# A four-layer graph network on one core: products with features stationary and the adjacency moving, and layer 1 within one turn

## The chip, the cores and the metric

The kernel runs on one core of one Trainium2 chip. The core has five engines with queues of their own: TensorE (PE; PEld is its weight load), VectorE (DVE), ScalarE (ACT), GpSimd (POOL) and SyncE (SP). They work in order and wait for each other on semaphores. The metric is the device time of one execution in microseconds.

## The reference

There are 16 graphs (batches) of 1024 nodes with 64 features. `adj` is a random 0/1 matrix with about 4 neighbours a row. Four layers follow each other, each of the form `x = x + layer(relu(layernorm(x)))`:

```
L0: relu(D0 (A+I) D0 (h @ K))                               one product with the adjacency
L1: g = D1 (A+I) D1;  concat(h, g h, g g h, g g g h) @ W.T + b   three products in a row
L2: drop some neighbours of nodes with over 10; per feature the weighted sum of the
    0.25, 0.5 and 0.75 quantiles over the neighbours left and the node; (h + agg) -> two-layer MLP
L3: A @ (h @ W3) + b3                                       one product
```

D0 and D1 are diagonal matrices made of the row sums. float32 results are wanted, so the kernel splits each float32 operand of a product into three bf16 parts whose sum is exact enough.

## The kernel before

A graph's 1024 nodes are 8 tiles of 128 rows. The work of a graph is spread over several turns of one loop, unrolled at build time: in turn i, graph n = i+1 has its adjacency loaded and cast, b = i goes through layer 0 and the first part of layer 1, p = i-1 through the end of layer 1, the neighbour lists and the start of the gather, c = i-2 through the sorting of the gathered rows, and d = i-3 through the MLP's end and layer 3. There are 20 turns. The order on each engine is written out by hand (the loops over `turns` at L325 for SP, L424 POOL, L488 ACT, L750 PE, L1229 DVE), and nothing reorders it.

**The product** (`product`, L587 to L598): for each of 8 output tiles, each of 8 blocks of the adjacency and each of the three bf16 parts, a 128x128 block of the transposed adjacency is loaded as weights and 64 feature columns are moved through it: 192 matmuls. The diagonal blocks come from `loop_diag`, where A+I is formed by the DVE (`add_loops`, L1096). Layer 0 and layer 3 first multiply by their weights (`node_linear`, L580). Layer 1 multiplies h at once by all four weight blocks (L815), ACT scales and stores the result (`layer1_parts`, L467), and each `propagate` (L1216) adds the next block.

**The neighbour lists.** PE builds for each tile a row of keys (`row_keys`, L658), the DVE takes the 8 largest (`row_list`, L1159), and `row_numbers` (L1163) turns them into row numbers and releases the gather. It stands in graph p's turn on the DVE.

**The gather** (L392 to L422, on POOL): 72 indirect DMAs for a graph, each of 128 rows of 64 floats, from the table in HBM to which SP has stored the normed features h2. Two semaphores (LANES = 2) alternate between them, and before each even one POOL waits until the last one on its semaphore has landed:

```
                    if issued[0] % LANES == 0:
                        at_least(pool, one, (issued[0] // LANES) * 16)
```

**The sort** (`sort_1` to `sort_6`, `merge_first`, `merge_rest`, then `wide_sum`, `narrow_weighing`, `narrow_sum`) is done by the DVE on the gathered rows. Ahead of `sort_1(c)` the DVE waits for all 72 gathers of graph c (L1280). In a turn this stands right behind `row_numbers(p)` with p = c+1: between the release of a graph's gather and the wait for it lies one whole turn of the DVE.

`slow_v` and `slow_pe` hold a branch that only runs when more than 128 nodes of a graph have long lists; this input doesn't take it.

## Time and profile before

| what | value |
|---|---|
| median of 3 runs (lowest, highest) | 2492.29 us (2474.55, 2503.77) |
| the profiled execution's own time | 2465.37 us |
| its span, first to last instruction | 2463.5 us |
| mean granted TensorE clock | 0.705 |
| PE busy, DVE busy, POOL busy, ACT busy | 62%, 68%, 55%, 19% |
| issues of the gather (L403) | 1152, mean 1159 ns |

The busy shares are means over the span. The chain that ended last is followed back from the last instruction; a busy engine need not be on it. The busy time of a gather's issue is POOL's; the rows move after it.

### The profile page before, as it was taken

What the parts mean: (1) busy time and instruction counts of PE and PEld (TensorE: products, weight loads), DVE (VectorE), ACT (ScalarE), POOL (GpSimd) and SP (SyncE); (2) the same over time, 40 slices, a digit from 0 to 9 for tenths busy, and PEclk for the clock granted to TensorE, in tenths of its full rate; (3) what the DMA queues carried; (4) which work ended last, traced back from release to release, by engine and by line L of the source; (5) the groups of instructions that cost most, each with busy time, mean ns of one, the idle gap of its engine ahead of it and who ended that gap; (6) DMA issues with size and microseconds to landing.
All of it is one profiled execution on the core that took longest, in us unless ns stands there. A gap on an engine that the chain in (4) does not pass through costs nothing.

```text
span 2463.5 us, 48127 instructions
## 1 busy us (share of the span) xinstructions
PE 1519.5 (62%) x20741; PEld 1193.8 (48%) x20741; DVE 1664.1 (68%) x2491; ACT 469.8 (19%) x868; POOL 1345.4 (55%) x1190
## 2 busy tenths in 40 slices
PE   2666567575676767566765756667675767664404
PEld 2555346464554646455554545446554545544303
DVE  1544777869477686948777695777868586867444
ACT  3230221203022120302122030211213130110000
POOL 1036665656646665655566565564656556666630
PEclk9776767676686667677686867767776777766555
DMA  3232232313123231313223131231323131211110
GB/s 98 70 80 30 44 71 31 86 23 94 22 42 70 32 87 22 94 21 68 46 41 77 22 94 21 51 66 27 87 29 90 24 76 21 27 21 27 20 16 5
DMA packets 106544, 121.61 MB, mean 49 GB/s; under 512 B 71326, under 2 KB 71454, under 8 KB 106270
## 3 DMA queue, kind: packets, MB, share of 16 engines
q0 software_dynamic: 36864, 37.82, 13.4%
q1 hardware_dynamic: 69406, 79.95, 10.8%
q8 instruction: 194, 3.18, 0.5%
q14 instruction: 80, 0.66, 0.1%
HBM read 109.23 MB, written 8.45 MB: 48 GB/s over the span
## 4 chain that ended last, share of the span: by engine, by line
DVE 31%; DMA 24%; PE 18%; issue 12%; POOL 6%; another core or an unknown queue 5%; ACT 3%; DVEq 1%; POOLq 0%; ACTq 0%; SPq 0%
DMA slots<-h_rows,row_no 23%; PE ps_prod L596 7%; POOL slots L403 6%; DVE slots L972 4%; PE ps_misc L583 3%; DVE lists L1160 2%; DVE slots L971 2%; PE ps_misc L815 2%; PE ps_tr L575 1%; DVE slots L980 1%; PE ps_misc L768 1%; ACT h_t L439 1%; DVE slots L1052 1%; DVE xc L952 1%
## 5 line engine op out<-in xcount | busy, mean ns | idle before, releaser
L403 POOL DMA_INDIRECT slots<-h_rows,row_no x1152 | 1334.9, 1159 | 1024.3 <-DMA slots<-h_rows,row_no 535.6
L596 PE MATMUL ps_prod<-mid,adj_t 128*128 128x64 bf16 x3584 | 484.1, 212 | 39.2 <-issue 38.4
L596 PE MATMUL ps_prod<-low,adj_t 128*128 128x64 bf16 x3584 | 482.7, 211 | 39.1 <-issue 38.1
L596 PEld LDWEIGHTS ps_prod<-mid,adj_t 128*128 128x128 bf16 x3584 | 379.6, 110 | 57.2 <-issue 56.1
L596 PEld LDWEIGHTS ps_prod<-low,adj_t 128*128 128x128 bf16 x3584 | 379.4, 110 | 44.8 <-issue 44.0
L596 PE MATMUL ps_prod<-y,adj_t 128*128 128x64 bf16 x2688 | 346.9, 207 | 24.8 <-issue 24.0
L596 PEld LDWEIGHTS ps_prod<-y,adj_t 128*128 128x128 bf16 x2688 | 275.6, 107 | 34.2 <-issue 33.0
L1160 DVE MAX8 lists<-ps_key 128x8 f16<-128x1024 f32 x128 | 157.8, 1233 | 58.5 <-PE ps_key L667 30.8
L575 PE MATMUL ps_tr<-ident_f,h 128*64 128x128 f32 x256 | 59.5, 413 | 212.5 <-DVEq L1317 184.6
L439 ACT ACTIVATE adj_t<-ps_tr 128x1024 bf16<-128x1024 f16 x128 | 122.6, 1025 | 265.1 <-PE ps_tr L564 264.5
L815 PE MATMUL ps_misc<-w_l_sb,h_t 65*128 65x256 f32 x256 | 132.8, 673 | 61.5 <-ACT g_l L473 49.6
L439 ACT ACTIVATE h_t<-ps_tr 64x512 f32<-64x512 f32 x128 | 72.6, 586 | 513.6 <-PE ps_tr L575 474.6
L460 ACT ACTIVATE adj_n<-adj_f 128x1024 f16<-128x1024 f32 x128 | 134.6, 1053 | 147.2 <-PE ps_key L631 92.6
L971 DVE TENSOR_TENSOR slots<-slots 128x1280 f32<-128x1280 f32 (+2 forms) x80 | 151.4, 1892 | 8.0 <-DVE select L1108 0.5
L1218 DVE TENSOR_TENSOR y<-ps_prod,scales 128x512 f32<-128x512 f32 x32 | 22.1, 692 | 198.7 <-remote 124.9
L972 DVE TENSOR_TENSOR slots<-slots 128x1280 f32<-128x1280 f32 (+2 forms) x80 | 150.8, 1885 | 0.0
L575 PEld LDWEIGHTS ps_tr<-ident_f,h 128*64 128x64 f32 x256 | 40.9, 170 | 221.9 <-issue 215.1
L596 PE MATMUL ps_prod<-g_l,adj_t 128*128 128x64 bf16 x896 | 138.7, 224 | 12.6 <-issue 12.3
L453 ACT ACTIVATE stat<-stat,eps_col 128x8 f32<-128x8 f32 x64 | 19.2, 299 | 608.8 <-DVEq L955 423.9
L583 PE MATMUL ps_misc<-w_l_sb,h_t 64*128 64x64 f32 x512 | 99.8, 373 | 53.4 <-ACT h_t L439 53.4
L815 PEld LDWEIGHTS ps_misc<-w_l_sb,h_t 65*128 65x128 f32 x256 | 75.1, 324 | 114.9 <-ACT g_l L473 83.4
L583 PEld LDWEIGHTS ps_misc<-w_l_sb,h_t 64*128 64x128 f32 x512 | 94.3, 281 | 65.2 <-ACT h_t L439 65.2
(211 smaller groups left out, 3630.9 us busy)
## 6 DMA issues: line engine op xcount, KB each, us to landing
adj_f<-in_adj SPq DMA_DIRECT2D x128, 512.0 KB
slots<-h_rows,row_no POOLq DMA_INDIRECT x1152
x<-in_x SPq DMA_DIRECT2D x16, 256.0 KB
h_rows<-h SPq DMA_DIRECT2D x16, 256.0 KB
out<-x SPq DMA_DIRECT2D x16, 256.0 KB
y<-in_L_gnn_W SPq DMA_DIRECT2D x1, 64.0 KB
w_sb<-in_L_gnn_W SPq DMA_DIRECT2D x2, 32.0 KB
h_rows<-zeros SPq DMA_DIRECT2D x2, 32.0 KB, 1.5
```

Of the source, the lines that this page charges most:

```text
L403: pool.indirect_dma_start(out=slots[:, slot_of(par, s), t * C:(t + 1) * C], out_offset=None, in_=table[par][:, :], in_offset=bass.Indirect ...
L439: act.activation(dst, view, ACT.Copy, scale=scale).then_inc(tr_free, 1)
L460: act.activation(adj_n[:, t * N:(t + 1) * N], adj_f[:, k % RING, :], ACT.Copy, accum_out=deg[:, t:t + 1]).then_inc(cast_done, 1)
L575: last = nc.tensor.transpose(tr_bank(f"{name}.{i}", g)[0:C, t * P:(t + 1) * P], src[:, tt * C:(tt + 1) * C], ident_f[:, :])
L583: last = nc.tensor.matmul(ps_misc[:, t * C:(t + 1) * C], h_t[0:C, t * P:(t + 1) * P], w_sb[:, :], start=True, stop=True)
L596: last = nc.tensor.matmul(ps_prod[:, t * C:(t + 1) * C], block_t, part(j), start=(j == 0 and k == 0), stop=(j == T - 1 and k == 2))
L768: last = nc.tensor.matmul(ps_misc[:, t * C:(t + 1) * C], hid_t[:, t * P:(t + 1) * P], w2_sb[:, :], start=False, stop=(t == T - 1))
L815: last = nc.tensor.matmul(ps_misc[:, t * 4 * C:(t + 1) * 4 * C], h_t[:, tt * P:(tt + 1) * P], w_l1_sb[:, :], start=True, stop=True)
L952: step(v.scalar_tensor_tensor(tiles(xc), over_c(s_sum), -1.0 / C, tiles(src), ALU.mult, ALU.add))
L971: st.done(v.tensor_tensor(low_to, first, second, ALU.min))
L972: step(v.tensor_tensor(high_to, first, second, ALU.max))
L1160: step(v.max(out=lists[:, t * SLOTS:(t + 1) * SLOTS], in_=read_key(f"row{t}", g)))
```

## The change

Products swap their operands. The features, now laid out as value and rest side by side (`y_mid`, `z_mid`, 128 columns in bf16: top and middle part), are the weights, and 512 columns of the transposed adjacency move through them; the third part is a second matmul of 64 output rows. The result comes out turned (features on partitions) in a `ps_tr` bank, ACT copies it to `columns_t`, and a float32 matmul with the layer's weights (or with `both_ident`, which adds the two parts) turns it back. Layer 0 and layer 3 so apply their weights behind the product, not ahead. In layer 1 the weights' blocks are summed into the bank ahead of the product (`own_weights`), and the loop I is added by `loop_rows`. `g_l1`, `loop_diag`, `layer1_parts`, `add_loops`, `own_part` and `layer1_in` go.

The roles become n = i+1, b = i, c = i-1, d = i-2 in 19 turns. All of layer 1, the neighbour lists, `row_numbers` and the gather's release now belong to graph b; the sort, the MLP and layer 3's product to c = b-1; d only has its result added and stored. `adj_t`, `select_t` and `h2` have two buffers in place of three.

```diff
-                      for role, ahead in (("n", 1), ("b", 0), ("p", -1), ("c", -2), ("d", -3))})
+                      for role, ahead in (("n", 1), ("b", 0), ("c", -1), ("d", -2))})
...
             for turn in turns:
-                if turn["p"] is not None:
-                    gather(turn["p"])
+                if turn["b"] is not None:
+                    gather(turn["b"])
...
+            def own_weights(name, g, part):
+                for i in range(2):
+                    tr_turn(f"{name}.{i}", g)
+                    nc.tensor.matmul(tr_bank(f"{name}.{i}", g)[:, :], w_l1_sb[:, part, :],
+                                     h1_t[:, i * HALF:(i + 1) * HALF], start=True, stop=False)
+
+            def turned_half(name, g, i, pair_of, low_of, begun=False, loops=False):
+                dst = tr_bank(f"{name}.{i}", g)
+                if i == 0:
+                    pe.wait_ge(parts_ready, PARTS[name, g] + 1)
+                tr_turn(f"{name}.{i}", g)
+                settle(pe)
+                for j in range(T):
+                    cols = slice(j * N + i * HALF, j * N + (i + 1) * HALF)
+                    if j > 0:
+                        nc.tensor.matmul(dst[0:C, :], low_of[:, j * C:(j + 1) * C], adj_t[g % 2][:, cols],
+                                         start=False, stop=False)
+                    last = nc.tensor.matmul(dst[:, :], top_halves(pair_of)[:, j, :], adj_t[g % 2][:, cols],
+                                            start=(j == 0 and not begun), stop=(j == T - 1))
...
+            def turned_back(name, columns, g, weights, start):
+                for i in range(2):
+                    pe.wait_ge(tr_free, TR[f"{columns}.{i}", g] + 1)
+                    for t in range(i * (T // 2), (i + 1) * (T // 2)):
+                        last = nc.tensor.matmul(ps_prod[:, t * C:(t + 1) * C], columns_t[:, t * P:(t + 1) * P],
+                                                weights[:, :], start=start, stop=(start or t == T - 1))
                 last.then_inc(prod_full, 1)
...
+            def loop_rows(name, g):
+                prod_turn(name, g)
+                nc.tensor.matmul(ps_prod[:, :], ident_f[:, :], y, start=True, stop=False)
```

The new order on PE, for graphs b and c:

```diff
+                b, c = [turn[role] for role in "bc"]
+                if b is not None:
+                    place_of(b)
+                    transpose_adjacency(b)
+                    pe.wait_ge(tr_free, TR[f"adj{T - 1}", b] + 1)
+                    for i in range(2):
+                        turned_half("h0", b, i, y_mid, low, loops=True)
+                    prod_turn("lin0", b)
+                    turned_back("lin0", "h0", b, w_l0_sb, True)
+                    pe.wait_ge(select_ready, b + 1)
+                    compact(b)
...
+                    transpose_features("h1", b, lambda t: h_rows[:, t, :], C + 1)
...
+                    own_weights("v1", b, DEPTH - 1)
+                    for i in range(2):
+                        turned_half("v1", b, i, y_mid, low, begun=True)
+                    loop_rows("v1", b)
+                    turned_back("v1", "v1", b, both_ident, False)
+                if c is not None:
+                    spread_wide(c)
+                if b is not None:
+                    own_weights("v2", b, DEPTH - 2)
+                    for i in range(2):
+                        turned_half("v2", b, i, y_mid, low, begun=True)
+                    loop_rows("v2", b)
+                    turned_back("v2", "v2", b, both_ident, False)
+                if c is not None:
+                    transpose_features("agg", c, lambda t: agg[:, t, :], C)
+                if b is not None:
+                    own_weights("v3", b, DEPTH - 3)
+                if c is not None:
+                    hidden_rows(c, 0)
+                if b is not None:
+                    turned_half("v3", b, 0, y_mid, low, begun=True)
+                if c is not None:
+                    hidden_rows(c, 1)
+                if b is not None:
+                    turned_half("v3", b, 1, y_mid, low, begun=True)
+                    loop_rows("v3", b)
+                    pe.wait_ge(dropped_ready, b + 1)
+                    row_keys(b, 0)
+                    turned_back("v3", "v3", b, both_ident, False)
+                    row_keys(b, 1)
+                    cross_drops(b)
+                    row_keys(b, 2)
+                    count_over(b)
+                if c is not None:
+                    mlp_rows(c)
+                if b is not None:
+                    row_keys(b, 3)
+                    row_keys(b, 4)
+                if c is not None:
+                    for i in range(2):
+                        turned_half("h3", c, i, z_mid, low_z)
+                if b is not None:
+                    row_keys(b, 5)
+                    row_keys(b, 6)
...
+                    turned_back("lin3", "h3", c, w_l3_sb, False)
+                if b is not None:
+                    row_keys(b, 7)
```

The new order on the DVE, whole:

```diff
+                if c is not None:
+                    weights(c)
+                if b is not None:
+                    select_wide(b)
                 if d is not None:
+                    add_layer3(d)
                 if c is not None:
                     for one in gathered[c % 2]:
                         dve.wait_ge(one, (c // 2 + 1) * GATHERS // LANES * 16)
                     dve.wait_ge(h2_in_slot, c + 1)
                     sort_1(c)
+                    st.wait()
+                    sort_2(c)
+                    sort_3(c)
+                if b is not None:
+                    layer0_out(b)
+                    norm_stats(x[b % 4], y)
+                if c is not None:
+                    sort_4(c)
+                if b is not None:
+                    norm_apply("norm1", b, h_rows[:, :, 0:C], s_root)
+                    dve.sem_inc(feat_ready, 1)
+                    wide_keys(b)
+                if c is not None:
+                    sort_5(c)
+                    sort_6(c)
                     slow_v(c)
                     st.wait()
                     merge_first(c)
                 if b is not None:
+                    propagate(b, "lin1")
                 if c is not None:
                     merge_rest(c)
                     wide_sum(c)
+                if n is not None:
+                    degrees(n)
+                if b is not None:
+                    propagate(b, "v1")
+                if c is not None:
                     narrow_weighing(c)
                     narrow_sum(c)
+                    aggregate(c)
+                if b is not None:
+                    propagate(b, "v2")
+                    widest(listed[:, :], key_w[:, :], key_left)
+                    wide_drops(b)
+                row_lists(0, 2)
+                if b is not None:
+                    layer1_out(b)
+                    wide_lists(b)
+                row_lists(2, 3)
+                if b is not None:
+                    flag_crowds(b)
+                if c is not None:
+                    add_mlp(c)
+                    norm_stats(x[c % 4], z)
+                row_lists(3, 4)
+                if c is not None:
+                    norm_apply("norm3", c, z)
+                    split(z_mid, low_z)
+                if b is not None:
+                    norm_stats(x[b % 4], tiles(h2[b % 2]))
+                row_lists(4, 5)
+                if b is not None:
+                    norm_apply("norm2", b, tiles(h2[b % 2]))
+                    dve.sem_inc(h2_ready, 1)
+                row_lists(5, 6)
                 if n is not None:
+                    dve.wait_ge(x_loaded, (n + 1) * 16)
+                    norm_stats(x[n % 4], y)
+                row_lists(6, 7)
+                if n is not None:
+                    norm_apply("norm0", n, y, d0[n % 2])
+                    split(y_mid, low)
+                row_lists(7, 8)
+                if b is not None:
+                    row_numbers(b)
```

On SP, x is loaded ahead of a turn's first two adjacency tiles, and h2 is stored at the end of a turn. On ACT, the copies of the turned halves take the place of `layer1_parts` and `feature_rows`.

## Rows read from the trace of the kernel before

**Rows 1.** The page: busy time, share of the span and instructions of each engine.

```profile
PE 1519.5 (62%) x20741; PEld 1193.8 (48%) x20741; DVE 1664.1 (68%) x2491; ACT 469.8 (19%) x868; POOL 1345.4 (55%) x1190
```

**Rows 2.** The page: chain that ended last, shares of the span by line.

```profile
DMA slots<-h_rows,row_no 23%; PE ps_prod L596 7%; POOL slots L403 6%; DVE slots L972 4%; PE ps_misc L583 3%; DVE lists L1160 2%; DVE slots L971 2%; PE ps_misc L815 2%; PE ps_tr L575 1%; DVE slots L980 1%; PE ps_misc L768 1%; ACT h_t L439 1%; DVE slots L1052 1%; DVE xc L952 1%
```

**Rows 3.** One line's instructions, L1165: duration min/median/max, first and last start.

```profile
L1165 DVE TENSOR_SCALAR row_no<-row_no_f x16: 203/204/205, 146.5 to 2248.0; 128x81 int32<-128x81 f32 x16
```

**Rows 4.** Timeline, POOL: first and last issue of the eighth gather, start of the last gather.

```profile
1127.86 3.02 POOL L403 DMA_INDIRECT slots<-h_rows,row_no  x1 [12.76 <-DVEq L1166]
...
1263.21 1.16 POOL L403 DMA_INDIRECT slots<-h_rows,row_no  x1 [0.30 <-issue]
...
2249.06 3.03 POOL L403 DMA_INDIRECT slots<-h_rows,row_no  x1 [6.26 <-DVEq L1166]
```

**Rows 5.** Timeline, POOL: end of the last gather, 14 pairs from first to second row.

```profile
2327.96 0.94 POOL L403 DMA_INDIRECT slots<-h_rows,row_no  x1 [0.49 <-DMA slots<-h_rows,row_no]
...
2370.73 0.94 POOL L403 DMA_INDIRECT slots<-h_rows,row_no  x1 [1.77 <-DMA slots<-h_rows,row_no]
2371.97 0.94 POOL L403 DMA_INDIRECT slots<-h_rows,row_no  x1 [0.31 <-issue]
```

**Rows 6.** Windows: length, busy time by engine, granted clock, DMA share, GB/s.

```profile
1127.20:1267.30 140.10, 92.34 (x1309) 73.56 (x1305) 103.89 (x155) 29.19 (x54) 83.23 (x72) 0.71 0.28 54
2345.00:2372.00 27.00, 0.00 (x0) 0.00 (x0) 0.00 (x0) 0.00 (x0) 14.72 (x17) 0.50 0.21 20
```

**Rows 7.** Timeline, DVE: a sort behind its row numbers; the last sort; the last addition.

```profile
1127.24 2.82 DVE L979 TENSOR_TENSOR slots<-slots 128x2560 f32<-128x2560 f32 x1 [0.25 <-DVE row_no L1165]
...
2375.93 2.83 DVE L979 TENSOR_TENSOR slots<-slots 128x2560 f32<-128x2560 f32 x1 [48.67 <-DMA slots<-h_rows,row_no]
...
2459.64 0.69 DVE L1288 TENSOR_TENSOR x<-x,ps_prod 128x512 f32<-128x512 f32 x1 [8.71 <-PE ps_prod L795]
```

**Rows 8.** Timeline, DVE: the four longest waits between 1127.2 and 1267.3 us.

```profile
1205.18 0.69 DVE L1218 TENSOR_TENSOR y<-ps_prod,scales 128x512 f32<-128x512 f32 x1 [9.41 <-PE ps_prod L596]
...
1229.20 0.69 DVE L1251 TENSOR_TENSOR z<-ps_misc,mask 128x512 f32<-128x512 f32 x1 [3.76 <-PE ps_misc L768]
...
1244.31 0.69 DVE L1225 TENSOR_TENSOR y<-ps_prod,scales 128x512 f32<-128x512 f32 x1 [8.91 <-remote]
...
1256.93 1.23 DVE L1160 MAX8 lists<-ps_key 128x8 f16<-128x1024 f32 x1 [3.06 <-issue]
```

**Rows 9.** Timeline, DVE: from the weights to the next sort; selection; merge, weighing, end.

```profile
1133.77 0.17 DVE L1169 TENSOR_SCALAR scale<-wide 128x8 f32<-128x8 bf16 x1 [0.25 <-DVE x L1288]
...
1137.19 2.83 DVE L971 TENSOR_TENSOR slots<-slots 128x2560 f32<-128x2560 f32 x1
...
1143.10 1.22 DVE L1108 TENSOR_TENSOR select<-places,place 128x1024 bf16<-128x1024 f16 x1
...
1170.40 0.43 DVE L971 TENSOR_TENSOR xc<-merged 128x256 f32<-128x256 f32 x1
...
1178.91 4.03 DVE L1052 TENSOR_TENSOR slots<-slots,weight 128x1536 f32<-128x1536 f32 x3
...
1186.93 0.69 DVE L1209 TENSOR_TENSOR mid<-g_l 128x512 f32<-128x512 f32 x1
```

**Rows 10.** Timeline, PE: prices of matmuls of kinds that the change adds.

```profile
1145.58 3.73 PE L627 MATMUL ps_key<-adj_n,select 128*128 128x512 f16 x16
...
1251.29 3.67 PE L583 MATMUL ps_misc<-w_l_sb,h_t 64*128 64x64 f32 x16 [3.24 <-ACT h_t L439]
1254.89 1.03 PE L663 MATMUL ps_key<-select_t,dropped 128*128 128x512 bf16 x2
...
2429.52 2.07 PE L684 MATMUL ps_misc<-h_t,w_sb 64*128 64x512 f32 x2 [0.78 <-ACT merged L485]
```

**Rows 11.** Windows: stretches on the DVE's critical work, at half and at full clock.

```profile
1167.00:1187.00 20.00, 11.57 (x48) 7.22 (x48) 18.79 (x32) 8.77 (x24) 11.50 (x10) 0.50 0.45 121
...
1208.40:1216.80 8.40, 7.78 (x212) 6.99 (x212) 7.36 (x23) 0.94 (x2) 4.47 (x4) 1.00 0.20 20
```

More of the change, by code:

```diff
@@ L325, in _ @@
             for turn in turns:
-                n, p, d = [turn[role] for role in "npd"]
+                n, b, d = [turn[role] for role in "nbd"]
                 if n is not None:
+                    load_x(n)
                     load_adjacency(n, range(RING))
@@ L488, in _ @@
             for turn in turns:
-                n, b, p, c, d = [turn[role] for role in "nbpcd"]
+                n, b, c = [turn[role] for role in "nbc"]
                 def casts(first, last):
@@ new lines, in mlp_rows @@
+            def mlp_rows(g):
+                misc_turn("mlp", g)
+                nc.tensor.matmul(ps_misc[:, :], ones[0:3, :],
+                                 bias_rows[:, 0, :].unsqueeze(1).to_broadcast([3, T, C]), start=True, stop=False)
+                for t in range(T):
+                    last = nc.tensor.matmul(ps_misc[:, t * C:(t + 1) * C], hid_t[:, t * P:(t + 1) * P],
+                                            w2_sb[:, :], start=False, stop=(t == T - 1))
+                last.then_inc(misc_full, 1)
@@ L1065, in narrow_sum @@
                 one, two, three, last = [wires(par, s, 1, 1, F_COLS)[:, 0, :] for s in (2, 3, 4, 15)]
-                st.done(v.tensor_tensor(agg[:, :], one, two, ALU.add))
+                st.done(v.tensor_tensor(agg, tiles(one), tiles(two), ALU.add))
                 step(v.tensor_tensor(three, three, last, ALU.add))
-                step(v.tensor_tensor(agg[:, :], agg[:, :], three, ALU.add))
+                step(v.tensor_tensor(agg, agg, tiles(three), ALU.add))
                 dve.sem_inc(slots_read, 1)
@@ L1206, in layer1_in @@
-            def layer1_in(g):
-                dve.wait_ge(misc_free, MISC[f"lin1.{T // 2 - 1}", g] + 1)
-                src = g_l1[:, :, DEPTH * C:(DEPTH + 1) * C]
-                step(v.tensor_tensor(tiles(mid), src, g_top_halves(DEPTH), ALU.subtract))
-                step(v.tensor_tensor(low[:, :], mid[:, :], all_top_halves(mid[:, :]), ALU.subtract))
-                dve.sem_inc(parts_ready, 1)
-            def own_part(g):
-                step(v.tensor_tensor(tiles(x[g % 4]), tiles(x[g % 4]), g_l1[:, :, 0:C], ALU.add))
@@ new lines, in propagate, with layer1_out @@
+            def propagate(g, name):
+                dve.wait_ge(prod_full, PROD[name, g] + 1)
+                step(v.tensor_tensor(y, by_tile(ps_prod), over_c(d1_sq[g % 2]), ALU.mult))
+                dve.sem_inc(prod_free, 1)
+                split(y_mid, low)
+            def layer1_out(g):
+                dve.wait_ge(prod_full, PROD["v3", g] + 1)
+                step(v.tensor_tensor(y, by_tile(ps_prod), over_c(d1[g % 2]), ALU.mult))
+                dve.sem_inc(prod_free, 1)
+                step(v.tensor_tensor(tiles(x[g % 4]), tiles(x[g % 4]), y, ALU.add))
@@ new lines, in add_layer3, with aggregate @@
+            def add_layer3(g):
+                dve.wait_ge(prod_full, PROD["lin3", g] + 1)
+                step(v.tensor_tensor(x[g % 4][:, :], x[g % 4][:, :], ps_prod[:, :], ALU.add))
+                dve.sem_inc(prod_free, 1)
+                dve.sem_inc(result_ready, 1)
+            def aggregate(g):
+                step(v.tensor_tensor(agg, agg, tiles(h2[g % 2]), ALU.add))
+                dve.wait_ge(misc_full, MISC["spread", g] + 1)
+                step(v.tensor_tensor(agg, agg, by_tile(ps_misc), ALU.add))
+                dve.sem_inc(misc_free, 1)
+                dve.sem_inc(feat_ready, 1)
@@ L1229, in _, with add_mlp @@
+            def add_mlp(g):
+                dve.wait_ge(misc_full, MISC["mlp", g] + 1)
+                step(v.tensor_tensor(z, by_tile(ps_misc), over_c(mask[:, g, :]), ALU.mult))
+                dve.sem_inc(misc_free, 1)
+                step(v.tensor_tensor(tiles(x[g % 4]), tiles(x[g % 4]), z, ALU.add))
             for turn in turns:
-                n, b, p, c, d = [turn[role] for role in "nbpcd"]
+                n, b, c, d = [turn[role] for role in "nbcd"]
                 st.restart()
```

449 lines of the change are left out of this document (144 added, 305 removed).

## Prediction

> **What bounds the kernel now.** I first read the page's busy shares: no engine is above 68% [rows 1], so the time is made of something other than one engine's work. The chain of waits that ended last [rows 2] puts its largest share, 23%, on the gather's transfers. The row numbers of the 16 graphs start from 146.5 to 2248.0 us [rows 3], so one turn takes (2248.0 - 146.5) / 15 = **140.1 us**. From the last row numbers to the last sort there are 2375.9 - 2248.0 = 127.9 us, and from there to the end 2463.5 - 2375.9 = 87.6 us [rows 3, 7]. So 146.5 + 15 x 140.1 + 127.9 + 87.6 = 2463.5, the whole span.
>
> A turn holds two things side by side. One is a gather: the eighth one issues from 1127.9 to 1264.4, 136.5 us [rows 4]. The other is the DVE, which works 103.9 of 140.1 us [rows 6]; its four longest waits in that turn, on PE, sum to 25.1 us [rows 8], and I count 27 with the short ones. Its own way through a turn, gaps between instructions included, is thus 140.1 - 27 = 113 us. The two fit beside each other only because a graph's rows are wanted one turn after their release: the sort at 1127.24 starts 0.25 us behind the next graph's row numbers and finds its rows there [rows 7].
>
> Why is a gather so long? POOL generates one issue in 0.94 us, then each pair waits for a transfer. At the end of the last gather 14 pairs take 2370.7 - 2328.0 = 42.8 us, 3.06 us a pair [rows 5], part of it in a window in which PE, DVE and ACT do nothing at all [rows 6]. So it is the landing of the transfers that sets the pace, and idle engines don't speed it up beyond this.
>
> **The central step: the distance between release and use.** In the new order `row_numbers(b)` is the last thing in the DVE's turn. The next turn begins with `weights(c)`, `select_wide`, `add_layer3` and then the wait for the gather of c, which is the graph just released. Everything behind that wait, sorts, layer 1, key rows, row numbers, is in order on the DVE and must end before POOL may begin the next gather. Gather and DVE chain were parallel; now they are a loop in series. A turn costs the gather plus the chain.
>
> **The gather, exposed.** Lower bound 36 x 3.06 = 110 us. Upper bound, the last gather before: 2372.9 - 2249.1 = 123.8 us, whose first issue took 3.03 us beside the DVE's sorts [rows 4, 5]; now the DVE is idle then, and only x and three adjacency tiles load at its start. I take 118, add 1.1 for the start of POOL and 3.0 from the last issue's end to the sort [rows 3, 4, 5, 7]: **122 us**, between 114 and 128. The Trainium skill (DMA: Bandwidth & Descriptors, Anatomy of one DMA) gives some 2.0 us plus bytes over bandwidth for a DMA of this path; with 0.94 us of generation that is about 3.0 us a pair, an estimate that would make the gather 109 and the total some 130 us less than mine.
>
> **The DVE's chain.** Off the 113 us: beside the gather now lie the weights, 3.4 us, the selection, 1.5, and layer 3's addition, 0.8 [rows 8, 9], in sum 5.8. Gone are the loop diagonals, `own_part`, the two additions of `g_l1`, and the scaling ahead of layer 0's product, about 5 instructions of 0.7 us; one such is added for "lin1", and two tiny ones: net 3.4. **104 us** stay.
>
> **TensorE in that chain.** The swap does not make the product cheaper. 16 matmuls of 512 columns take 3.73 us [rows 10], so 32 take 7.5, at full clock. The old product with its 192 matmuls lies within an 8.4 us window at full clock [rows 11]. At half clock two such matmuls take 1.03 us [rows 10], so 32 take 15 to 16. New behind each product: a copy by ACT (0.6 us), the loop rows (float32, 512 columns, 1.1 to 2.07 us) and the turning back, 8 tiles like the 3.67 us of L583 [rows 10]. A link from parts ready to result is about 14 us at full clock and 23 at half, where it was 9 to 13. Cover by the DVE between links: merges and wide sum 8.5 us, weighing and sum 8.0 plus the aggregate's 1.6 [rows 9], then `widest` and `wide_drops`, 9. Walking through the order of both engines from the sort on, I get these waits on PE at full clock in the products: 4.4 us before "v1", 3.7 before "v2", 8.5 before key row 0 (agg's turning, own weights, two hidden halves and a whole product lie ahead of it on PE), 3.0 before row 1, 2.7 for the MLP, 5.4 for key row 5 behind layer 3's product, sum **28**. The same walk with everything at half clock gives **65**. PE is nearly idle during the gather: place, transposes, layer 0 and compact are some 40 us of it, the rest is empty. Its clock was 0.50 where it was sparsely used (1167 to 1187 us) and in the empty window, and 1.00 in a dense product [rows 6, 11]. I take **40**: nearer to the full clock, since the new products are dense, with the start cold. The Trainium skill (TensorE: Matmul & The Clock Gate, What's actually happening) has sustained activity release the half clock and idleness restore it; by it alone the products run at 2.4 GHz and the total would be some 180 us less.
>
> Layer 0's product, the adjacency's transposes and compact are hidden beside the 122 us of the gather; they took PE well under 60 us. ACT loses the `g_l1` copies and gains the halves' copies; SP's moved transfers and POOL's few setup operations lie beside the adjacency loads; the buffers cut from three to two are free by then. I cost these at nothing; without the gather as cover, the 40 us of PE would come onto the chain.
>
> **The sum.** Turn: 122 + 104 + 40 = **266 us**, against 140.1. The first row numbers come later than 146.5: no gather lies ahead of them, but the three links of layer 1 are longer and layer 0 comes behind the transposes; bounds 0 and 50 us more, I take 25: 172. The end changes from 87.6 to about 92, by layer 3's longer link. Total 172 + 15 x 266 + 122 + 92 = **4376 us**, of one profiled execution whose own time was 2 us over its span before. The runs shown had a median 1% above it, within the terms' uncertainty: 4380.
>
> **The rivals.** (a) Half clock all through the chain: 122 + 104 + 65 = 291 a turn, 172 + 15 x 291 + 214 = 4750; with a gather of 128, 4845. For it: 0.50 wherever PE is sparse; against: dense products ran at 1.00. Chance 0.12. (b) The waits on PE hide better than in my walk (15 us) and the gather takes 114: 233 a turn, 3880. Chance 0.1. (c) **Faster**: the gather stays hidden, the DVE is the bound, and its 3.4 us fall away in each of 16 turns: 2465 - 55, about 2400. Its place is the wait ahead of `sort_1`; it decides if gather plus chain fit into 140 us, so if the gather were under 36 us, 0.5 us an issue. The rows show 0.94 us for the issue alone, and the order in the diff leaves no turn between. By the Trainium skill (Perfetto Trace Analysis, Identifying the Most-Contended Engine) the engine with the highest occupancy should be optimized first; that is the DVE, whose work shrinks by 3%, and it would say about 2400 too. The trace disagrees: 32% of the DVE's span is waiting. Chance 0.02. (d) The longer links are covered by some slack and time stays within 1%: 0.01. The forecast has the remaining 0.75.
>
> **Numbers.** The range takes in (b) and most of (a): 3850 to 4800. 1% is about what a measurement of this kernel tells from no change. Faster 0.02, same 0.01, slower 0.97.
>
> **What the changed profile would show.** The largest wait of the DVE is `sort_1` on the gather, some 110 to 115 us in each of 16 turns. POOL is idle for about 145 us between gathers, released by the DVE's row numbers; its issues take 0.94 us nearly always. Row numbers lie 266 us apart. DVE busy is about 101 us a turn, under 40% of the span; PE's clock is low on the mean, near 0.6. If the wait ahead of the sort is short, the central step is wrong; if turns are over 290 us, the clock; if the DVE's waits on PE are under 20 us, my walk.

## Result and profile after

The changed kernel takes **4082.64 us** (median; 4075.13 to 4089.87), beside 2498.03 us (2474.55 to 2518.18) for the kernel before: 1.640 times as long, 95% interval 1.627 to 1.652. (Ratios, here and below, leave out executions that were disturbed, so they are not exactly the quotients of the medians.) Each experiment's ratio is to the kernel before as it was timed beside it; its medians there are 2433 to 2506 us. The profiled execution took 4082.39 us, its span 4080.6. The forecast was 4376, so it was right in kind and 7% too high.

The busy row of the page, which answers to [rows 1]; the first part of the chain of waits by line, which answers to [rows 2]; and two groups of instructions (busy time, mean ns of one, then idle time ahead of them and its releaser):

```profile
PE 1788.0 (44%) x8885; PEld 882.2 (22%) x8997; DVE 1621.1 (40%) x2443; ACT 463.6 (11%) x756; POOL 1103.2 (27%) x1194
...
L405 POOL DMA_INDIRECT slots<-h_rows,row_no x1152 | 1092.5, 948 | 2885.5 <-DVEq L1185 2144.8 <-DMA slots<-h_rows,row_no 535.3 <-issue 205.3
...
L1006 DVE TENSOR_TENSOR slots<-slots 128x2560 f32<-128x2560 f32 x16 | 45.2, 2825 | 1798.9 <-DMA slots<-h_rows,row_no 1798.9
```

DVE and POOL did not get more work: the DVE works 1621.1 us (1664.1 before) and fell from 68% to 40% of a longer span, POOL 1103.2 us (1345.4), from 55% to 27%. Each stands still while the other works: the DVE 1798.9 us ahead of `sort_1`'s first instruction (L1006), POOL 2144.8 us until the DVE's row numbers are counted (L1185). Together they account for nearly the whole span.

The row numbers of the 16 graphs (the line that answers to [rows 3]), and the timeline of DVE and POOL in a steady turn:

```profile
L1184 DVE TENSOR_SCALAR row_no<-row_no_f x16: 203/204/204, 154.5 to 3876.2; 128x81 int32<-128x81 f32 x16
```

```profile
2015.10 2.83 DVE L1006 TENSOR_TENSOR slots<-slots 128x2560 f32<-128x2560 f32 x1 [114.38 <-DMA slots<-h_rows,row_no]
...
2144.37 0.20 DVE L1184 TENSOR_SCALAR row_no<-row_no_f 128x81 int32<-128x81 f32 x1
...
2145.44 0.94 POOL L405 DMA_INDIRECT slots<-h_rows,row_no  x1 [133.20 <-DVEq L1185]
...
2260.04 0.94 POOL L405 DMA_INDIRECT slots<-h_rows,row_no  x1 [0.30 <-issue]
...
2263.86 2.83 DVE L1006 TENSOR_TENSOR slots<-slots 128x2560 f32<-128x2560 f32 x1 [113.11 <-DMA slots<-h_rows,row_no]
```

A turn is (3876.2 - 154.5) / 15 = **248.1 us**, against 140.1. In this one the row numbers start at 2144.37, the gather runs from 2145.44 to 2260.98, the next sort starts at 2263.86: 119.5 us. From the sort at 2015.10 to its row numbers there are 129.3 us in which POOL issues nothing. The two halves follow each other without overlap; before, the sort stood 0.25 us behind the other graph's row numbers [rows 7].

The DVE's waits within that chain (start, duration, [idle time before it <- releaser]), and windows of the whole gather and of four stretches of the chain (length, busy time by engine, granted clock, DMA share, GB/s):

```profile
2050.65 0.36 DVE L998 TENSOR_TENSOR merged<-slots 128x192 f32<-128x192 f32 x1 [1.08 <-issue]
...
2069.57 0.17 DVE L1116 TENSOR_SCALAR wide<-stat 128x8 bf16<-128x8 f32 x1 [6.45 <-ACT root L472]
...
2085.85 0.69 DVE L1221 TENSOR_TENSOR y_mid<-ps_prod,scales 128x512 f32<-128x512 f32 x1 [3.47 <-PE ps_prod L614]
...
2103.12 1.23 DVE L1179 MAX8 lists<-ps_key 128x8 f16<-128x1024 f32 x1 [6.01 <-PE ps_key L684]
2105.84 1.23 DVE L1179 MAX8 lists<-ps_key 128x8 f16<-128x1024 f32 x1 [1.49 <-PE ps_key L684]
...
2112.64 0.69 DVE L1246 TENSOR_TENSOR z_mid<-ps_misc,mask 128x512 f32<-128x512 f32 x1 [0.45 <-PE ps_misc L774]
...
2134.26 1.23 DVE L1179 MAX8 lists<-ps_key 128x8 f16<-128x1024 f32 x1 [7.83 <-PE ps_key L684]
```

```profile
1895.00:2012.00 117.00, 24.35 (x142) 11.44 (x140) 5.05 (x16) 6.64 (x9) 68.67 (x72) 0.60 0.20 27
2015.10:2144.40 129.30, 85.27 (x420) 41.72 (x426) 95.76 (x136) 22.20 (x39) 0.00 (x0) 0.78 0.11 33
2029.00:2042.00 13.00, 0.90 (x5) 0.93 (x6) 12.22 (x15) 2.25 (x4) 0.00 (x0) 0.50 0.12 40
2052.00:2069.00 17.00, 13.53 (x40) 4.35 (x42) 10.38 (x20) 3.39 (x7) 0.00 (x0) 0.74 0.10 32
2069.00:2086.00 17.00, 16.41 (x92) 8.00 (x93) 12.14 (x19) 1.70 (x5) 0.00 (x0) 1.00 0.01 1
2086.00:2104.00 18.00, 17.50 (x69) 6.95 (x68) 11.03 (x26) 3.64 (x6) 0.00 (x0) 1.00 0.00 1
```

The seven waits, the first of them for nothing that the profile shows ("issue"), sum to 1.08 + 6.45 + 3.47 + 6.01 + 1.49 + 0.45 + 7.83 = 26.8 us, so the DVE's own way is 129.3 - 26.8 = 102.5. The 6.45 us ahead of the degrees (L1116) are put down to ACT's root. ACT's timeline shows what that had waited for:

```profile
2067.66 0.60 ACT L443 ACTIVATE columns_t<-ps_tr 128x512 f32<-128x512 f32 x1 [3.40 <-PE ps_tr L594]
2068.16 1.05 ACT L467 ACTIVATE adj_n<-adj_f 128x1024 f16<-128x1024 f32 x1
...
2069.33 0.21 ACT L472 ACTIVATE root<-stat 128x8 f32<-128x8 f32 x1
```

The copy of the second half of product "v1" stands ahead of the root on ACT's queue, and a cast of the next adjacency between them. So this is a wait for the new product by way of ACT's order. The window of the gather shows 24 us of PE's work and 5 of the DVE's in 117 us. In the chain the granted clock is 0.50 (1.2 GHz) at first, 0.74 on the mean from 2052 to 2069, where product "v1" lies, and 1.00 (2.4 GHz) from there to 2104.

### The profile page after: what moved, and what is told of

Same layout as the page of the kernel before. It is cut to its first block, busy times and chain, and to the rows that moved or that the text cites. A ratio compares the mean times of both kernels' runs of the same rounds, so it can differ in the third digit from the quotient of the medians.

```text
span 4080.6 us, 24253 instructions
## 1 busy us (share of the span) xinstructions
PE 1788.0 (44%) x8885; PEld 882.2 (22%) x8997; DVE 1621.1 (40%) x2443; ACT 463.6 (11%) x756; POOL 1103.2 (27%) x1194
## 4 chain that ended last, share of the span: by engine, by line
DMA 39%; PE 25%; DVE 23%; issue 9%; POOL 2%; ACT 1%; DVEq 0%; POOLq 0%; SPq 0%; ACTq 0%
DMA slots<-h_rows,row_no 39%; PE ps_tr L594 8%; PE ps_tr L592 8%; DVE slots L999 3%; DVE lists L1179 2%; DVE slots L998 2%; POOL slots L405 2%; PE ps_prod L614 2%; PE ps_tr L597 1%; PE ps_misc L774 1%; DVE slots L1006 1%; DVE slots L1007 1%; PE ps_misc L703 1%; PE ps_tr L580 1%; DVE slots L1032 1%
## 5 line engine op out<-in xcount | busy, mean ns | idle before, releaser
L405 POOL DMA_INDIRECT slots<-h_rows,row_no x1152 | 1092.5, 948 | 2885.5 <-DVEq L1185 2144.8
L1006 DVE TENSOR_TENSOR slots<-slots 128x2560 f32<-128x2560 f32 x16 | 45.2, 2825 | 1798.9 <-DMA slots<-h_rows,row_no 1798.9
L594 PE MATMUL ps_tr<-adj_t,y_mid 128*128 128x512 bf16 x960 | 393.8, 419 | 0.0
L592 PE MATMUL ps_tr<-adj_t,low 128*64 128x512 bf16 x896 | 390.6, 436 | 0.0
L443 ACT ACTIVATE columns_t<-ps_tr 128x512 f32<-128x512 f32 (+1 forms) x192 | 112.8, 595 | 1163.7 <-PE ps_tr L594 947.9
L594 PEld LDWEIGHTS ps_tr<-adj_t,y_mid 128*128 128x128 bf16 x1024 | 96.6, 98 | 404.0 <-issue 404.0
L594 PE MATMUL ps_tr<-adj_t,z_mid 128*128 128x512 bf16 x255 | 111.9, 449 | 78.2 <-DVEq L992 78.2
L592 PEld LDWEIGHTS ps_tr<-adj_t,low 128*64 128x64 bf16 x896 | 99.2, 111 | 199.9 <-issue 199.9
L580 PE MATMUL ps_tr<-h_t,w_l_sb 65*128 65x512 f32 x192 | 122.7, 773 | 3.7 <-ACT columns_t L443 3.7
L998 DVE TENSOR_TENSOR slots<-slots 128x2560 f32<-128x2560 f32 (+1 forms) x64 | 116.8, 1825 | 5.6
L999 DVE TENSOR_TENSOR slots<-slots 128x2560 f32<-128x2560 f32 (+1 forms) x64 | 116.4, 1818 | 0.0
L597 PE MATMUL ps_tr<-adj_t,low 128*64 128x512 bf16 x128 | 57.3, 448 | 110.4 <-DVEq L992 75.2
L592 PE MATMUL ps_tr<-adj_t,low_z 128*64 128x512 bf16 x224 | 104.6, 467 | 0.0
L614 PEld LDWEIGHTS ps_prod<-both_ident,columns_t 128*128 128x128 f32 x768 | 92.0, 192 | 15.3 <-issue 15.3
L614 PE MATMUL ps_prod<-both_ident,columns_t 128*128 128x64 f32 x768 | 91.8, 273 | 0.0
```

Of the source, the lines that this page charges most:

```text
L405: pool.indirect_dma_start(out=slots[:, slot_of(par, s), t * C:(t + 1) * C], out_offset=None, in_=table[par][:, :], in_offset=bass.Indirect ...
L443: act.activation(dst, view, ACT.Copy, scale=scale).then_inc(tr_free, 1)
L580: nc.tensor.matmul(tr_bank(f"{name}.{i}", g)[:, :], w_l1_sb[:, part, :], h1_t[:, i * HALF:(i + 1) * HALF], start=True, stop=False)
L592: nc.tensor.matmul(dst[0:C, :], low_of[:, j * C:(j + 1) * C], adj_t[g % 2][:, cols], start=False, stop=False)
L594: last = nc.tensor.matmul(dst[:, :], top_halves(pair_of)[:, j, :], adj_t[g % 2][:, cols], start=(j == 0 and not begun), stop=(j == T - 1))
L597: nc.tensor.matmul(dst[0:C, :], low_of[:, j * C:(j + 1) * C], adj_t[g % 2][:, cols], start=False, stop=False)
```

## The experiments

My theory (S, for series): the gather lost its cover, and gather and DVE chain add up; the products and the clock are side matters. The rivals: (P) the products with features stationary are what costs; (C) TensorE's low clock after the empty gather makes the chain long.

**1. The old products, the new distance.** The kernel before, in which the DVE waits, ahead of `sort_1`, for the newest gather as well; nothing else is changed.

```diff
                     for one in gathered[c % 2]:
                         dve.wait_ge(one, (c // 2 + 1) * GATHERS // LANES * 16)
+                    for one in (gathered[p % 2] if p is not None else ()):
+                        dve.wait_ge(one, (p // 2 + 1) * GATHERS // LANES * 16)
```

> The kernel before with one wait more: ahead of sort_1(c) the DVE also waits for the gather of p, which it released just before. Theory S (gather and DVE chain in series): a turn is 119 us of gather plus the DVE's 113 us of its own plus 15 to 27 us of waits on PE, 247 to 259 us; with the last gather's turn worked off alone, 4150 to 4320 us in all. Rival P (the new products and their turning back are what costs the time): this kernel keeps the old products, so it stays within 10% of before, under 2750 us.

Measured: 3914.97 us, ratio 1.588 (1.572 to 1.604). Row numbers, and the largest wait of the DVE (us in all, times, longest):

```profile
L1165 DVE TENSOR_SCALAR row_no<-row_no_f x16: 202/204/206, 144.9 to 3624.3; 128x81 int32<-128x81 f32 x16
```

```profile
DVE slots L979 <- DMA slots<-h_rows,row_no: 1763.5, 15, 119.2
```

The row numbers come every 232.0 us on the mean of 15, but the first stretch, up to the second graph's row numbers, holds no sort and so no wait:

```profile
268.94 0.20 DVE L1165 TENSOR_SCALAR row_no<-row_no_f 128x81 int32<-128x81 f32 x1
```

From there on a turn is (3624.3 - 268.9) / 14 = **239.7 us**; the kernel before, counted so, has (2248.0 - 263.9) / 14 = 141.7. One wait, without any of the new arithmetic, makes some 1420 (3914.97 - 2498.03) of the 1585 us. Theory S holds. The time still missed my 4150 to 4320 us: half of the miss is that short first stretch, and the turn came out 7 us under my lower bound, since behind the wait the DVE hardly stands for the products at all. One reason shows in the groups of PE's matmuls. Idle time that the engine's own "issue" makes ahead of the product's matmuls is 38.4 us for a group of 3584 in the kernel before (a row that did not stand ahead of the prediction):

```profile
L596 PE MATMUL ps_prod<-mid,adj_t 128*128 128x64 bf16 x3584 | 484.1, 212 | 39.2 <-issue 38.4
```

and 3.4 in this one:

```profile
L596 PE MATMUL ps_prod<-mid,adj_t 128*128 128x64 bf16 x3584 | 412.8, 203 | 3.4 <-issue 3.4
```

Without a gather beside them, the old products are fed evenly. Layer 3's product (L795), which in this order runs into the start of the gather, shows the other side: its three groups have 54.4 us of such idle time, and 3.4 in the kernel before.

**2. The new products, the old distance.** The changed kernel with a turn put between release and use: `sort_1` and all behind it work on the graph released two turns ago (c = -2, d = -3), only the weights go with the graph between; three buffers of `adj_t`, `select_t` and `h2`, x loaded behind the result's store again, and one turn more at the end.

```diff
-(("n", 1), ("b", 0), ("c", -1), ("d", -2))
+(("n", 1), ("b", 0), ("p", -1), ("c", -2), ("d", -3))
...
-                if c is not None:
-                    weights(c)
+                if p is not None:
+                    weights(p)
```

> The changed kernel with one turn put back between a gather's release and its use: roles c = i-2 and d = i-3, weights(p) for p = i-1, three buffers of adj_t, select_t and h2, x loaded behind the result's store. The new products and layer 1 in one turn stay. Theory S: the gather lies beside the DVE again, a turn is the DVE's 103 + 6 us plus some 26 us of waits on PE, about 135 us, and the whole 2350 to 2480 us. Rival P: the turn stays near 248 us or at least over 200, the whole over 3400 us.

Measured: **2454.77 us**, ratio 0.995 (0.992 to 0.999).

```profile
L1184 DVE TENSOR_SCALAR row_no<-row_no_f x16: 202/204/330, 158.9 to 2240.0; 128x81 int32<-128x81 f32 x16
```

```profile
DVE lists L1179 <- PE ps_key L684: 168.1, 31, 8.6
DVE wide L1116 <- ACT root L472: 97.6, 12, 17.3
...
DVE slots L1006 <- DMA slots<-h_rows,row_no: 50.1, 2, 41.3
```

The turn is back at 138.7 us (140.1 before), the sort waits for its rows in two turns only. All of the loss is gone with the distance restored, and the new arithmetic costs nothing in this order. P is out as the main cause. The low clock is too: it comes with the serial order, but 0.78 over the chain cannot make 108 us a turn of the DVE's 26.8 us of waits.

**3. The gather alone shorter.** The changed kernel with `LANES = 4` in place of 2, so that four gathers are under way.

> The changed kernel with LANES = 4 in place of 2: POOL waits for a transfer ahead of every fourth gather and not every second. Theory S with the pace set by a transfer's landing: the gather falls from 115 to 90 to 97 us (72 issues 1.24 us apart are 89), each turn falls by as much, and the whole by 16 x 18 to 25, to 3680 to 3800 us. Rival T (the DMA engines' throughput sets the pace of the gather): gather and time stay, 4050 to 4100 us.

Measured: 3725.94 us, ratio 1.511 (1.496 to 1.527). Row numbers come every (3547.6 - 158.0) / 15 = 226.0 us, the gather's 72 issues take 90 us, 1.25 apart. From first to last issue the gather is 24.5 us shorter; the DVE's wait ahead of the sort falls by (1798.9 - 1441.2) / 16 = 22.4 us and the turn by 22.1: the gather enters the turn one to one. It also shows that with two lanes the landing sets the pace, not POOL.

**4. The product's matmuls in another order.** The changed kernel alternates between weights of 64 columns (`low`) and of 128 (`y_mid`). Here all eight of `low` come in a row, then those of the pairs (the diff is shortened; layer 0's loop matmuls are sorted in the same way).

```diff
-for j: matmul(dst[0:C], low_of[j], ...); matmul(dst, top_halves(pair_of)[j], ...)
+matmul(dst, top_halves(pair_of)[0], ...)
+for j: matmul(dst[0:C], low_of[j], ...)
+for j in 1..7: matmul(dst, top_halves(pair_of)[j], ...)
```

> The changed kernel with the matmuls of a half regrouped: first the eight of the low part (64 weight columns), then those of the pair (128 weight columns), not by turns. In the changed kernel they start 0.327 us apart at full clock, and two of equal width 0.21 to 0.24. Theory W (a change of the weights' width keeps the next load from running beside the matmul): a product falls from 10.5 to 7.3 us; the waits on PE ahead of v1, v2, key row 0 and key row 5 shrink by about 3 us each, a turn by 8 to 12, the whole to 3890 to 3960 us. Rival (the spacing is the price of 512 columns whatever the order): product and time stay, 4070 to 4100 us.

Measured: 3912.41 us, ratio 1.586 (1.574 to 1.598). The timeline of PE in one product, first of the changed kernel, then of this one (start, us for all in the row, xcount):

```profile
2074.18 0.40 PE L592 MATMUL ps_tr<-adj_t,low 128*64 128x512 bf16 x1
2074.51 0.39 PE L594 MATMUL ps_tr<-adj_t,y_mid 128*128 128x512 bf16 x1
```

```profile
2219.56 1.91 PE L593 MATMUL ps_tr<-adj_t,low 128*64 128x512 bf16 x8 [0.59 <-DVEq L992]
2221.41 1.69 PE L603 MATMUL ps_tr<-adj_t,y_mid 128*128 128x512 bf16 x7
...
2225.08 1.69 PE L603 MATMUL ps_tr<-adj_t,y_mid 128*128 128x512 bf16 x7
```

Alternating, one starts every 0.33 us; in a row, every 0.22. A product falls from 10.0 us or a little more to 7.2, the turn to (3709.6 - 141.3) / 15 = 237.9, and the waits for key rows from 240.0 to 151.8 us. So P is true for some 10 us a turn. With them gone, the turn is no longer than the 239.7 us that the old products take in the same series (experiment 1).

**5. TensorE kept busy through the gather.** The changed kernel with 500 matmuls per turn into an unused bank, put on PE ahead of the turning of h1, and in a second form 529, so that they reach nearly up to that turning. They add work and leave none out.

```diff
+                    for i in range(529):
+                        nc.tensor.matmul(ps_misc[:, :], ident_b[:, :], adj_t[b % 2][:, 0:HALF],
+                                         start=True, stop=True)
```

> The changed kernel with 500 matmuls of 512 columns (results thrown away) on TensorE in each turn, issued after the wide rows' transpose, while the DVE waits for the gather: some 108 us of work at full clock in a wait of 117 us. Theory H (the half clock after the idle wait costs time in the first link of layer 1): h1's turning, lin1 and own_weights, 9.35 us at half clock, take half of that, so the waits ahead of degrees and v1, 7 us a turn, fall by 3 to 5: 4000 to 4040 us. Rival (the clock at the start of the chain is hidden by the DVE's sorts): 4070 to 4095 us. Should the extra matmuls outlast the wait, the time goes above 4100 us and tells nothing of this.

> As the kernel kept busy, with 529 idle matmuls and not 500, so that no more than about 1 us is left between them and h1's turning (with 500 it was 6.9 us, and the clock was back at 0.50 by then). Theory H: the first link (28 matmuls in 9.1 us at 0.50) halves, the waits ahead of degrees and of v1 fall by 3 to 5 us a turn against that kernel: 4030 to 4060 us. Rival (ACT's casts, which wait for adjacency tiles, set the wait ahead of degrees whatever PE does): 4090 to 4120 us. If the idle matmuls outlast the wait in some turns, up to 5 us a turn come on top, and PE shows no idle time ahead of h1.

Measured: 4106.46 us (turn 249.6) and 4105.82 (turn 249.5), ratios 1.642 and 1.692 to different executions of the kernel before. With 500, PE stood idle for 6.9 us on the mean ahead of the turning (110.8 us in 16) and the clock was 0.50 behind it, so that run tells nothing. With 529 the windows and the wait ahead of the degrees read:

```profile
2029.00:2042.00 13.00, 13.00 (x62) 5.88 (x60) 12.93 (x6) 0.00 (x0) 0.00 (x0) 1.00 0.00 0
...
2048.00:2055.00 7.00, 7.00 (x35) 3.14 (x33) 6.68 (x8) 1.75 (x3) 0.00 (x0) 1.00 0.22 75
```

```profile
DVE wide L1121 <- ACT root L472: 114.5, 16, 15.5
```

The clock is 1.00 where it had been 0.50, and the wait is the same: 114.5 us (116.6 in the changed kernel). The half clock up to the turning of h1 thus costs nothing: PE is done there before the DVE's parts for "v1" are, at either clock. The 23 us more of the whole lie in the wait ahead of the sort, 1826.5 us for 1798.9: beside busy PE the gather took a little longer. But the run does not settle the clock at product "v1", as PE's timeline shows. The changed kernel:

```profile
2057.01 0.64 PE L592 MATMUL ps_tr<-adj_t,low 128*64 128x512 bf16 x1
2057.57 0.61 PE L594 MATMUL ps_tr<-adj_t,y_mid 128*128 128x512 bf16 x1
```

With the 529 matmuls:

```profile
2067.97 0.59 PE L594 MATMUL ps_tr<-adj_t,y_mid 128*128 128x512 bf16 x1 [6.60 <-DVEq L997]
...
2070.02 0.64 PE L592 MATMUL ps_tr<-adj_t,low 128*64 128x512 bf16 x1
2070.58 0.61 PE L594 MATMUL ps_tr<-adj_t,y_mid 128*128 128x512 bf16 x1
```

PE stands for 6.60 us ahead of "v1" (4.55 in the changed kernel), for the parts from the DVE, and then issues again at 0.56 us a matmul, as in the changed kernel; at full clock they are 0.33 apart. Some 10 matmuls run so there, from 2055.5 to 2060.9, which makes about 10 x (0.56 - 0.33) = 2 us a turn. Layer 3's product, ahead of key row 5, starts in the same way in the changed kernel, after 5.2 us in which PE waits for its parts: some 9 matmuls, from 2121.2 to 2125.9, at a granted clock of 0.50, and so about 2 us more:

```profile
2120.00:2125.00 5.00, 3.83 (x8) 0.85 (x8) 4.57 (x7) 0.30 (x1) 0.00 (x0) 0.50 0.00 0
```

Both together, an estimate of about 4 us a turn, are the part of C that stands; no run took it away. The last expectation's rival blamed ACT's casts for the wait ahead of the degrees, and its time came true. Its reason names only one of the three things ahead of the root, the product, the copy of its half and the cast. Experiment 4 shortened the product by some 2.8 us and took this wait down by as much, (116.6 - 75.0) / 16 = 2.6 us a turn:

```profile
DVE wide L1116 <- ACT root L472: 75.0, 16, 15.3
```

**6. Both changes that help.** Experiment 2 with the order of 4.

> Gather a turn earlier and grouped matmuls, two lanes. The DVE with its waits would need 138.7 - 10 = 128 to 130 us a turn, the gather beside it takes 127 to 136 us and about 4 of handing over. Expected: the gather becomes the bound of some turns, turn 131 to 137 us, whole 2360 to 2430 us. Rival (DVE alone bounds it): turn 128 to 130, whole 2300 to 2330 us.

Measured: **2356.3 us**, ratio 0.943 (0.936 to 0.950), the fastest kernel of the study, just under the range that I expected.

```profile
L1184 DVE TENSOR_SCALAR row_no<-row_no_f x16: 202/204/329, 139.8 to 2131.5; 128x81 int32<-128x81 f32 x16
```

```profile
DVE slots L1006 <- DMA slots<-h_rows,row_no: 164.3, 15, 47.0
```

The turn is 132.8 us, and the sort waits again in 15 turns: POOL begins each gather 0.3 us behind the last issue of the one before, and the gathers have become the bound.

**7. More lanes where the gather is hidden.** That invites more gathers under way. The kernel before with four lanes, experiment 6 with four and with three, and, from the other side, the kernel before with one (`LANES` alone is changed in each).

> The kernel before with LANES = 4. If before is bound by the DVE and its waits on PE and the gather (124 to 136 us of a 140 us turn) lies wholly beside them, the turn stays 140 us; only the last gather, which nothing covers, shrinks by some 25 us: 2430 to 2475 us. Rival G (the gather's length sets the turn of before): the turn falls towards 115 us, the whole under 2250 us.

> As the kernel of two turns and grouped matmuls, with four lanes. The gather falls to about 105 us beside a busy DVE and never bounds a turn; the DVE with its waits does, 128 to 131 us; the last gather costs some 25 us less: 2280 to 2340 us. If it equals the kernel with two lanes but for those 25 us, the gather did not bound that one.

> The kernel of two turns and grouped matmuls with LANES = 3. With two lanes a turn is 132.8 us and the gather bounds it; with four PE got one matmul through every 2.8 us while POOL issued without a pause, and the time rose to 2933 us. Theory I (PE's supply of instructions starves only when POOL never waits for a transfer): three lanes still wait now and then, gather 100 to 115 us, turn 128 to 131, 2270 to 2340 us. Rival (three transfers in flight are too many as well): PE's gaps grow and the time lies above 2400 us.

> The kernel before with LANES = 1: POOL waits for the transfer before each gather. A gather takes 72 x 2.5 to 3.0 us = 180 to 215 us, more than the DVE's turn, so the gather bounds: turn 184 to 220 us, whole 3200 to 3800 us. Theory I also says that PE's gaps of the kind 'issue' ahead of the product, 147.6 us in all with two lanes and some 500 us with four, fall under 60 us, since POOL pauses after each issue. Rival (the gaps come with the number of gathers, not their pace): they stay near 148 us.

Measured: 3337.84 us (ratio 1.335, 1.322 to 1.347), 2933.3 (1.175, 1.165 to 1.186), 2737.55 (1.120, 1.104 to 1.136) and 4100.2 (1.689, 1.670 to 1.709). More lanes were to help a little (at most 2475 us expected in the kernel before, and at most 2340 with experiment 6), and did great harm. The timelines of PE and POOL in the kernel before with four lanes, and a window there:

```profile
1606.11 0.21 PE L596 MATMUL ps_prod<-mid,adj_t 128*128 128x64 bf16 x1 [2.59 <-issue]
1608.91 0.21 PE L596 MATMUL ps_prod<-low,adj_t 128*128 128x64 bf16 x1 [2.59 <-issue]
```

```profile
1605.53 0.95 POOL L403 DMA_INDIRECT slots<-h_rows,row_no  x1 [0.30 <-issue]
1606.78 0.94 POOL L403 DMA_INDIRECT slots<-h_rows,row_no  x1 [0.30 <-issue]
```

```profile
1605.00:1625.00 20.00, 1.47 (x7) 0.73 (x7) 0.00 (x0) 0.00 (x0) 15.12 (x17) 0.50 0.22 26
```

POOL issues every 1.25 us without waiting, and PE gets one matmul in 2.80 us, seven in the 20 us of the window, though it waits for nothing that the profile shows. POOL's last issue starts at 1644.25; PE's pace comes back some 8 us behind it:

```profile
1650.91 0.21 PE L596 MATMUL ps_prod<-low,adj_t 128*128 128x64 bf16 x1 [2.59 <-issue]
...
1653.01 0.21 PE L596 MATMUL ps_prod<-mid,loop_diag 128*128 128x64 bf16 x1 [0.49 <-issue]
```

So the starving outlasts POOL's issuing. Of the DMA queues only the gather's moves anything from 1600 to 1650 us (packets, MB, share of the 16 engines); the one that the page calls "instruction", q8, has no packet there:

```profile
q0 software_dynamic: 1211, 1.24, 30.7%
```

Three lanes starve PE too: POOL waits for landings 26 us in all there, 536 us with two lanes in the kernel before. In experiment 3 four lanes starve it as well (287 us by "issue" ahead of the float32 matmuls with `w_l_sb`, L614), but there the DVE waits for the gather in any case, and PE's work beside it has room. With one lane the other end is seen (groups of PE's matmuls):

```profile
L596 PE MATMUL ps_prod<-mid,adj_t 128*128 128x64 bf16 x3584 | 407.0, 202 | 0.1
```

The idle time by "issue" is gone, but each issue of the gather waits for the landing of the one before, so that they start 3.4 us apart on the mean, and a gather takes 232 to 248 us. I had expected 180 to 215 us a gather and 3200 to 3800 in all; the time passed that by the gather's length alone. Of what was tried two lanes are the best: against one and four in the kernel before, and against three and four in experiment 6.

## Why the prediction was right, and where it was off

**The central step** held. Experiment 1 makes the loss without the change's arithmetic, experiment 2 has the arithmetic without the loss. In turns: 141.7 with a turn between (the first stretch left out); 239.7 with the wait added (+98.0, serial order); 248.1 with the new products and halves in it (+8.4). The alternation's 10.2 (experiment 4) are more than these 8.4, so all the rest of the change, the turning back with its copies included, costs nothing on the balance; its parts were not measured alone.

**The sum**, term by term. Row numbers first at 154.5 (forecast 172), gather with its ends 119.5 a turn (122), the DVE's own way 102.5 (104), waits in the chain 26.8 (40), end 4080.6 - 3995.2 = 85.4 (about 92). The 295 us too much are 17 from the start, 15 x (266 - 248.1) = 268 from the turns, and some 10 from the last gather and the end. **The mis-sized term is the waits in the chain: 13.2 of the 17.9 us a turn**; the gather gives 2.5, the DVE's way 1.5, and the turn shown was itself 0.7 longer than the mean.

**Why that term was off.** I took 40 between a walk at full clock, 28, and one at half, 65, since the start would be cold. The sum at full clock was nearly exact, but by luck: 6.5 ahead of "v1" (4.4; it falls one step earlier, on the degrees), 3.5 ahead of "v2" (3.7), 6.0 and 1.5 at key rows 0 and 1 (8.5 and 3.0), 0.5 at the MLP (2.7), 7.8 at key row 5 (5.4), and 1.1 for none of these. The product took 10 us, not 7.5, by the alternation that no row of before showed. Experiment 4, with products of the length that my walk assumed, has a turn 10.2 us shorter, so some 17 us of waits: my walk counted about 11 too many, and the alternation put 10 back. The low clock was charged, but only at the start of "v1" and of layer 3's product, about 4 us (experiment 5), not 12.

**The gather**: 111 to 117 us from first to last issue, between my bounds of 110 and 123.8, nearer to the lower. That idle engines don't speed it up beyond the 3.06 us a pair held. The Trainium skill (DMA: Bandwidth & Descriptors, Anatomy of one DMA) gave 109 as an estimate; the trace has 111 to 117, so both the page and my 118 were within some per cent. (Its total would have been some 145 us under mine, 16 x 9, and not 130.)

**The page's rule on occupancy.** The Trainium skill (Perfetto Trace Analysis, Identifying the Most-Contended Engine) points to the engine with the highest occupancy. The DVE's work fell from 68% of 2463.5 us to 1621.1, about 3%, and the time rose by 64%: read as a forecast of the time, as in rival (c), the rule fails here by the measurement.

**The rivals.** (a), half clock throughout, is out: 0.78 over the chain, with 1.00 in its products but for the starts of "v1" and of layer 3's. (b) gives 3880 and 233 us a turn, and the result is nearer to it than to the forecast: 248.1 is 15 above its turn and 18 below mine. The waits (26.8, between 15 and 40) lie in the middle, the gather with its ends (119.5, between 114 and 122) nearer to mine. (c), faster, would have needed a hidden gather: 113 us of wait ahead of the sort say no. With a turn between, experiment 2 takes 2455 and experiment 6 2356 us, on either side of (c)'s 2400. (d), no change, is out with it: no slack covered the wait.

**The marks.** The wait ahead of the sort, 112 us by 16; POOL idle for 134 us a turn by the row numbers, 145 forecast; the DVE at 40%; a mean clock of 0.68, forecast near 0.6.

## What to carry to other kernels

Before a software pipeline is shortened by a turn, look for the longest transfer that is released in one turn and used in the next: nearly its whole length comes onto the path as soon as release and use stand back to back on one engine (experiment 1: a wait of 118 us, a turn 98 longer). Neither engine's busy time shows this; the distance in order between releaser and user does. A change that mixes new arithmetic with a new order should be run as two changes: here one was worth -5.7%, given its right order of matmuls (experiment 6), and the other (experiment 1) +59%.

## What the runs showed of the hardware

**Alternating weights of 64 and 128 columns cost.** A matmul of 512 moving columns starts 0.33 us after the one before when weights of 64 and 128 columns alternate, and 0.22 us within a row of one kind (both at a clock of 1.00). The two kinds differ in more than the width: in the tensor that the weights come from, its spacing, and the number of output rows. No run separated these.

**Many gathers under way starve TensorE.** Beside a gather with four lanes PE got one matmul in 2.80 us; with two, idle time by "issue" ahead of the product's matmuls was 38 us for a group of 3584; with one lane, or with no gather beside it, 0.1 to 4. The old products, with 192 small matmuls each, suffer more (turn 140.1 to 199.2 us from two lanes to four) than the new ones with 32 large (132.8 to 172.1). Fewer instructions may thus be the new arithmetic's advantage beside a gather; that was not tried by itself. What is short there is open. It is not a wait that the profile shows, no packet of the instruction queue lies in the starved stretch (experiment 7), and the starving goes on behind POOL's last issue; no run went further.

**The gather is slower beside a working DVE.** With two lanes a gather takes 132 us on the mean from first to last issue in the kernel before and 115 in the changed one, where the DVE stands still beside it. Part of it is the issue itself, 1159 ns on the mean for 948: the issue of 3.02 us at 1127.86 [rows 4] runs beside the sort's first instructions [rows 7], and beside an idle DVE nearly all take 0.94. So the serial order makes the gather some 17 us shorter, and loses still.
